# Batch 1's attention turned by VectorE and transfers instead of TensorE, with the last projections and energies moved ahead of its mixing

### What is the reference?

```python
def _L0_xattn_ref(teacher_logits, teacher_features, Wq, bq, Wk, bk):
    query = jnp.einsum('bnc,dc->bnd', teacher_features, Wq) + bq
    key = jnp.einsum('bnc,dc->bnd', teacher_features, Wk) + bk
    energy = jnp.einsum('bnd,bmd->bnm', query, key)
    attention = jax.nn.softmax(energy, axis=-1)
    return jnp.einsum('bln,bmn->blm', teacher_logits, attention)
...
x = x + _L0_xattn_ref(_layernorm(x), ctx_1024, Wq, bq, Wk, bk)
x = x + _L0_ffn_ref(_layernorm(x), gate_w, up_w, down_w, gate_scale, up_scale, down_scale)
```

### What does the change do?

Batch 1 goes the way of batches 2 and 3. The order of the lists of TensorE, VectorE, ScalarE, GpSimd and SyncE is changed with it. The same holds for the layout of batch 1's columns of x, and for the place in memory of the turned blocks (now `attn`, `steps` and half of `hT` for the three batches). Some transfers start from ScalarE's list rather than SyncE's.

```diff
-        attn_blocks = hT[:, 0, :].rearrange("p (j t c) -> p j t c", t=LT, c=32)
-        placed = [steps[:].rearrange("p (i k n) -> p i k n", i=4, k=NT),
-                  hT[:, 1, :].rearrange("p (i k n) -> p i k n", i=4, k=NT)]
+        attn_blocks = [None] + [hT[:, i, :].rearrange("p (j t c) -> p j t c", t=LT, c=32) for i in (0, 1, 0)]
+        placed = [None] + [buf.rearrange("p (i k n) -> p i k n", i=4, k=NT)
+                           for buf in (attn[:].rearrange("p a n -> p (a n)"), steps[:], hT[:, 1, :])]
...
# SyncE
-            load_x(2)
-            sp.dma_start(column[:, 1, :], w_cols[0, :, 1, :]).then_inc(column_landed[1], 16)
             load_weights(6)
+            place_attn(1)
             load_weights(7)
-            place_attn(2)
+            place_attn(2, range(2))
             load_xT(2)
+            place_attn(2, range(2, 4))
             load_weights(8)
             place_attn(3, range(2))
-            load_xT(3)
             load_weights(9)
             load_weights(10)
+            load_xT(3)
...
# VectorE
-            magic_numbers(3)
             invert_sum(1, 0)
             invert_sum(1, 1)
-            add_magic(1)
             invert_sum(1, 2)
             invert_sum(1, 3)
-            subtract_magic(1)
+            round_weights(1)
             x1_rows(0, 1)
+            turn_attn(1)
...
             x1_rows(2, 0)
             turn_rows(0)
+            magic_numbers(8)
             x1_rows(2, 1)
             x_parts(last)
             x_statistics(last)
+            round_weights(7)
             x1_rows(2, 2)
-            round_weights(7)
-            x1_rows(2, 3)
             bound_products()
             magic_numbers(9)
+            x1_rows(2, 3)
+            for k in range(KT):
+                copy_hT_lo(0, k)
             x1_rows(last, 0)
             scale_products()
             add_magic(9)
             magic_numbers(10)
-            for k in range(KT):
-                copy_hT_lo(0, k)
             x1_rows(last, 1)
-            x1_rows(last, 2)
+            subtract_magic(9)
             dve.wait_ge(down_s_landed, 16)
...
+            x1_rows(last, 2)
+            magic_numbers(11)
             x1_rows(last, 3)
-            subtract_magic(9)
-            magic_numbers(11)
...
# ScalarE
-            for k in range(NT):
-                copy_attnT(1, k)
...
+            square_column(1)
+            place_attn()
+            load_column(3)
+            shift_weights(6)
+            for l in range(LT):
+                layernorm(0, l)
+            square_column(2)
+            load_column(4)
+            shift_weights(7)
             square_column(3)
             load_column(5)
-            place_attn()
-            for l in range(LT):
-                layernorm(0, l)
-            shift_weights(7)
             shift_weights(8)
+            place_rows()
             square_column(4)
-            place_rows()
             square_column(5)
             shift_weights(9)
...
# TensorE
             mix(0, 2)
-            mix(0, 3)
-            transpose_attn(1)
-            mix(1, 0)
-            pe.wait_ge(attnT_done, 2 * NT)
             project(3, 0)
             project(3, 1)
-            mix(1, 1)
+            mix(0, 3)
             energies(3)
-            mix(1, 2)
-            mix(1, 3)
-            for b in (2, 3):
+            for b in range(1, NB):
                 for l in range(LT):
                     mix(b, l)
```

More of the change, by code:

```diff
@@ L141, in build_xattn_ffn @@
         e_bank = bank[4:6] + bank[0:2]
-        t_bank = [e_bank, [bank[6], bank[7], bank[2], bank[6]]]
-        mix_bank = [[bank[i] for i in order] for order in ([2, 3, 2, 3], [3, 2, 3, 2], [6, 7, 3, 2], [6, 7, 3, 2])]
+        t_bank = e_bank
+        mix_bank = [[bank[2], bank[3], bank[2], bank[3]]] * 2 + [[bank[6], bank[7], bank[2], bank[3]]] * 2
         acc_bank = bank[0:4]
@@ L177, in build_xattn_ffn @@
         attn_turned = sem("attn_turned")
-        attn_landed = [sem(f"attn_landed{b}") for b in (2, 3)]
+        attn_landed = [None] + [sem(f"attn_landed{b}") for b in range(1, NB)]
         mixed = sem("mixed")
@@ L222, in attn_blocks_of @@
         def attn_blocks_of(b, i, g):
-            return (placed[b - 2][32 * g:32 * (g + 1), i, :, :].rearrange("p k n -> p (k n)"),
-                    attn_blocks[32 * i:32 * (i + 1), 4 * g:4 * (g + 1), :, :].rearrange("p k t c -> p (k t c)"))
+            return (placed[b][32 * g:32 * (g + 1), i, :, :].rearrange("p k n -> p (k n)"),
+                    attn_blocks[b][32 * i:32 * (i + 1), 4 * g:4 * (g + 1), :, :].rearrange("p k t c -> p (k t c)"))
         block = stack.enter_context(nc.Block())
@@ L255, in place_attn @@
             def place_attn(b, groups=range(4)):
-                sp.wait_ge(attn_turned, (b - 1) * NT)
+                sp.wait_ge(attn_turned, b * NT)
+                if b == NB - 1:
+                    sp.wait_ge(attn_landed[b - 1], 16 * 16)
                 for i in groups:
                     for g in range(4):
-                        sp.dma_start(*attn_blocks_of(b, i, g)).then_inc(attn_landed[b - 2], 16)
+                        sp.dma_start(*attn_blocks_of(b, i, g)).then_inc(attn_landed[b], 16)
             sp.dma_start(wT[:, 0:CT, :], wqk[0]).then_inc(wT_landed[0], 16)
@@ L378, in round_weights @@
                 nc.gpsimd.tensor_tensor(w, m, w, ALU.add).then_inc(pool_summed, 1)
+                if t == 5:
+                    ln_factors(0, 1)
                 if t == 8:
@@ L390, in _ @@
             round_weights(5)
-            ln_factors(0, 1)
             ln_factors(2, 0)
@@ L503, in turn_attn @@
                 if b == NB - 1:
-                    dve.wait_ge(attn_landed[0], 16 * 16)
+                    dve.wait_ge(attn_landed[1], 16 * 16)
                 for n in range(NT):
                     dve.wait_ge(attn_done, b * NT + n + 1)
-                    nc.vector.transpose(attn_blocks[:, :, n, :], attn_at[b][:, n, :].rearrange("p (j c) -> p j c", c=32)
+                    nc.vector.transpose(attn_blocks[b][:, :, n, :], attn_at[b][:, n, :].rearrange("p (j c) -> p j c", c=32)
                                         ).then_inc(attn_turned, 1)
@@ L514, in turn_rows @@
                 if b == 0:
-                    dve.wait_ge(attn_turned, 2 * NT)
+                    dve.wait_ge(attn_turned, 3 * NT)
                 for l in range(LT):
@@ L585, in _ @@
                 energy_max(1, n)
-            magic_numbers(3)
             invert_sum(1, 0)
             invert_sum(1, 1)
-            add_magic(1)
             invert_sum(1, 2)
             invert_sum(1, 3)
-            subtract_magic(1)
+            round_weights(1)
             x1_rows(0, 1)
+            turn_attn(1)
             for n in range(NT):
                 energy_max(2, n)
-                if n >= 2:
-                    invert_sum(2, n - 2)
-            invert_sum(2, 2)
+                if n:
+                    invert_sum(2, n - 1)
             x_parts(1)
@@ L603, in _ @@
             turn_attn(2)
+            magic_numbers(3)
             magic_numbers(4)
+            magic_numbers(5)
             x1_rows(0, 3)
[L606 to L613, removed]
             last = NB - 1
@@ L616, in _ @@
                 energy_max(last, n)
-            h_parts(0, 3)
+                if n:
+                    invert_sum(last, n - 1)
+            h_parts(0, 0)
+            invert_sum(last, 3)
+            x1_rows(1, 0)
+            turn_attn(last)
+            for l in range(1, LT):
+                h_parts(0, l)
             h_statistics(0)
-            for n in range(NT):
-                invert_sum(last, n)
+            round_weights(3)
+            x1_rows(1, 1)
+            magic_numbers(6)
+            round_weights(4)
             x1_rows(1, 2)
-            turn_attn(last)
+            x_parts(2)
+            x_statistics(2)
             magic_numbers(7)
@@ L625, in _ @@
             round_weights(6)
-            x_parts(2)
-            x_statistics(2)
-            magic_numbers(8)
             x1_rows(2, 0)
             turn_rows(0)
+            magic_numbers(8)
             x1_rows(2, 1)
@@ L784, in place_attn @@
             def place_attn():
-                act.wait_ge(attn_turned, 2 * NT)
+                act.wait_ge(attn_turned, 3 * NT)
+                act.wait_ge(attn_landed[2], 16 * 16)
                 for i in range(2, 4):
                     for g in range(4):
-                        act.dma_start(*attn_blocks_of(3, i, g)).then_inc(attn_landed[1], 16)
+                        act.dma_start(*attn_blocks_of(3, i, g)).then_inc(attn_landed[3], 16)
             def place_rows():
@@ L806, in copy_attnT @@
                 act.wait_ge(attnT_filled, b * NT + (k + 1))
-                nc.scalar.activation(attnT[:, k, :], t_bank[b][k][:], ACT.Copy).then_inc(attnT_done, 1)
+                nc.scalar.activation(attnT[:, k, :], t_bank[k][:], ACT.Copy).then_inc(attnT_done, 1)
             def copy_qk(b, i):
@@ L811, in copy_qk @@
```

(54 more changed lines are left out.)

### What does the profiler show before the change?

One profiled execution on the slowest core, in us unless ns is written; L12 is line 12 of the kernel. 1 busy time (PEld: TensorE's weight loads), 2 busy tenths in 40 slices (PEclk: granted clock), 3 DMA queues, 4 the chain that ended last, 5 costly groups with the idle time before them and its releaser, 6 DMA issues.

```text
span 343.9 us, 4282 instructions
## 1 busy us (share of the span) xinstructions
PE 338.8 (99%) x1393; PEld 156.2 (45%) x1393; DVE 221.6 (64%) x350; ACT 175.1 (51%) x262; POOL 130.7 (38%) x94
## 2 busy tenths in 40 slices
PE   8999999999999999999999999999999999999995
PEld 6454544444444444444444444444444444444442
DVE  0699998989988888857556427654653553243246
ACT  2578877372865755534477363446723323422230
POOL 1075174075000100106079725805983039970001
PEclk9999999999999999999999999999999999999999
DMA  7999599599342003100000320000013002420003
GB/s 237 421 416 415 178 352 367 174 324 289 129 123 61 0 0 79 44 2 0 1 0 0 74 49 3 0 0 0 0 48 74 0 2 92 185 89 0 2 0 122
DMA packets 13262, 37.40 MB, mean 109 GB/s; under 512 B 2625, under 2 KB 2881, under 8 KB 11457
## 3 DMA queue, kind: packets, MB, share of 16 engines
q1 hardware_dynamic: 11472, 30.56, 25.7%
q10 hardware_dynamic: 1776, 6.69, 6.1%
HBM read 26.75 MB, written 4.19 MB: 90 GB/s over the span
## 4 chain that ended last, share of the span: by engine, by line
PE 97%; DVE 2%; issue 0%; DVEq 0%
PE bank L1097 24%; PE bank L1098 24%; PE bank L1043 16%; PE bank L1107 11%; PE bank L1106 11%; PE bank L990 4%; PE bank L1003 4%; PE bank L1051 1%; PE bank L1018 1%; DVE attnT L747 1%; DVE attnT L742 1%; PE bank L1089 0%; DVE attn L559 0%; DVEq L741 0%
## 5 line engine op out<-in xcount | busy, mean ns | idle before, releaser
L659 DVE SCALAR_TENSOR_TENSOR attn<-bank,scales,attn 128x512 f32<-128x512 f32 x48 | 35.9, 749 | 72.2 <-PE bank L1098 69.6
L929 ACT ACTIVATE steps<-attn 128x512 f16<-128x512 f32 x48 | 30.2, 630 | 86.0 <-DVE attn L659 86.0
L1097 PE MATMUL bank<-hT,gate_q 128*128 128x512 f16 x192 | 72.8, 379 | 0.0
L1098 PE MATMUL bank<-hT,gate_q 128*128 128x512 f16 x192 | 72.8, 379 | 0.0
L1097 PE MATMUL bank<-hT,up_q 128*128 128x512 f16 x192 | 72.8, 379 | 0.0
L1098 PE MATMUL bank<-hT,up_q 128*128 128x512 f16 x192 | 72.8, 379 | 0.0
L1106 PE MATMUL bank<-down_q,steps 128*128 (+1 forms) x192 | 72.8, 379 | 0.0
L1107 PE MATMUL bank<-down_q,steps 128*128 (+1 forms) x192 | 72.8, 379 | 0.0
L664 DVE TENSOR_TENSOR steps<-attn,steps 128x512 f16<-128x512 f32 x48 | 45.5, 949 | 31.3 <-ACT steps L929 31.3
L926 ACT ACTIVATE attn<-bank,scales 128x512 f32<-128x512 f32 x48 | 32.7, 680 | 40.4 <-PE bank L1098 40.4
L340 POOL TENSOR_TENSOR magic<-magic,raw 128x1024 f32<-128x1024 f32 x18 | 44.6, 2475 | 15.0 <-ACT raw L770 13.4
(11 more groups left out here) (94 smaller groups left out, 402.2 us busy)
## 6 DMA issues: line engine op xcount, KB each, us to landing
raw<-in_w_all SPq DMA_DIRECT2D x18, 512.0 KB, 8.2
xT<-in_x_cols SPq DMA_DIRECT2D x4, 1024.0 KB, 10.1
column<-in_w_cols ACTq DMA_DIRECT2D x4, 1024.0 KB, 7.7
ctxT<-ctxT SPq DMA_DIRECT2D x56, 64.0 KB, 2.0
x_all<-in_x_rows SPq DMA_DIRECT2D x3, 1024.0 KB, 13.9
out_x<-x_all SPq DMA_DIRECT2D x12, 256.0 KB, 2.0
column<-in_w_cols SPq DMA_DIRECT2D x2, 1024.0 KB, 20.5
ctxT<-in_ctx_cols SPq DMA_DIRECT2D x7, 256.0 KB, 6.6
```

Of the source, the lines that this page charges most:

```text
L659: nc.vector.scalar_tensor_tensor(fused[:, q, :], gu_bank[q][1][:], col(scales, j * 2 + (IT + q)), silu[:, q, :], ALU.mult, ALU.mult).then_ ...
L929: nc.scalar.activation(f_hi[:, q, :] if hi is None else hi, fused[:, q, :], ACT.Copy).then_inc(f_hi_done, 1)
L1097: mm(dst[:], lhsT, hT_hi[b % 2][:, k, :], start=(k == 0), stop=False)
L1098: t = mm(dst[:], lhsT, hT_lo[b % 2][:, k, :], start=False, stop=(k == KT - 1))
```

### How fast was the old version?

| what | before |
|---|---|
| median of three runs | 346.79 us (346.35 to 347.08) |
| the profiled execution's own time | 345.76 us |
| its span | 343.9 us |
| TensorE busy | 338.8 us (99%) |
| VectorE busy | 221.6 us (64%) |
| ScalarE busy | 175.1 us (51%) |
| granted TensorE clock | 1.00 in all of the span's windows |

### What happened to the run time?

Change in run time: +2.5%.

The changed kernel takes 355.1 us (354.79 to 355.93, four runs), the kernel before 346.57 us beside it. The ratio is 1.0251, with a 95% interval of 1.0231 to 1.0271: 8.5 us slower. The profiled execution took 355.13 us and its span is 353.3 us, against 343.9.

The account below looks back on a forecast made before the run. TensorE was taken to bound the kernel, with 1.8 to 2 us to win; a first down product 0.7 to 2.7 us later, taken as 1.2 us, gave 348.0 us, range 344.9 to 351.0.

Parts of the forecast that it names:

- its sum: First down product 0.7 to 2.7 us later than before, taken as 1.2 us since some of the 13.4 us is slack.
- Where the kernel is bound, and what can be won: TensorE, gapless to the attention's end: dropping batch 1's sixteen transposes wins at most 1.8 to 2 us; added waits cost fully.
- The end of the attention decides: At the norms' bound, behind the last column square: first down product at 98.7 to 100.7 us, 0.7 to 2.7 us later.
- The second term: From the bound to the first down product: VectorE's chain of 13.4 us plus 0.7 us for x1_rows(2, 3).
- The first: ScalarE's last column square: ends one square of 2 us later, at 84.5 to 86.5 us.
- the one added square: On ScalarE: transfers issued ahead of two column squares, not one, so the last square ends 2 us later.
- sixteen more small transfers: Added by the change beside four VectorE transposes of 2.48 us a set; no time was given for their landing.

Follow-up runs that it names:

- two items of the list alone: Changed kernel with the two loads back on SyncE, square_column(2) and shift_weights(6) ahead of batch 3's issues, and column 4's load directly behind column 3's: 354.34 us.

### Why was the prediction wrong?

The prediction was 348.0 us, range 344.9 to 351.0; 355.1 was measured. Slower was forecast and is what came, but the loss is 8.5 us and not the 1.2 us of its sum.

- **Where the kernel is bound, and what can be won.** TensorE's list was said to set the time, with 1.8 to 2 us to win and every added wait paid in full. The gain was there: the transposes, the short wait behind them and the slower product after it had taken 2.06 us, and TensorE had worked without a gap. But the sum held no wait, and two came, 3.38 us ahead of batch 1's first mixing product and 1.87 us ahead of its fourth. With the low clock behind each of them they cost TensorE 10.15 us. Nor were they the only thing in the way. With two loads started 7 us later the first wait was gone and the kernel took 358.2 us, as the same wait then stood ahead of batch 2. With these loads back at their early time it was gone too, and the kernel took 354.1 us. A second chain of nearly the same length lay behind it.
- **The end of the attention decides.** The prediction's step was: the last column square ends one square late, at 84.5 to 86.5 us, VectorE takes up the bound 0.1 us later, and the first down product comes 14.1 us behind that, at 98.7 to 100.7 us. The place was right: in every changed kernel that product followed the bound by 15.1 to 16.7 us, and the rest of the kernel took what it had taken before. The size was not. The square ended at 91.4 us and the product came at 107.48. The second term was near, 15.35 us, with a new wait of 0.98 us for ScalarE's copies of the layer norm in it. The first was short by 5 to 7 us, for two reasons. Behind the starts of batch 3's transfers stand four column squares in ScalarE's list where there were two, and one weight shift more, while the prediction had added one square; so from the first of these starts to the end of the last square it took 25.2 us (66.23 to 91.4) and not 18.8 (63.70 to 82.5). And those starts began 2.5 us later, since they wait for batch 2's transfers to land.
- **The bound does not follow the square alone.** The prediction let one square move the bound by its full length. In the kernel before, VectorE was at its own list when the last square ended at 82.5 us and reached the bound 2.1 us later, so by these rows one square of 1.9 us more would have cost next to nothing:

```profile
82.51 1.95 DVE L524 TENSOR_TENSOR scales_sq<-consts 128x24 f32<-128x24 f32 x1
```

In the changed kernel VectorE's list again came last, at 92.13 us, 0.7 us behind the square. VectorE had stood idle for 7.73 us until batch 1's first mixing product was done. The prediction had this wait at nothing, so that slower came true is in part luck: the one added square by which it was argued would not have made it so.
- **The transfers were not priced.** This is the step that failed first. The prediction counts sixteen more small transfers, but puts their landing, and what moves beside them, at nothing. Loads of 2 MB that SyncE started at 14.6 and 16.2 us now start at 42 us, after 12 us in which the DMA engines were lightly used, and the columns 3 to 5 start at 71.6 us and later, where the first of these three started at 47.3 us before. A block transfer that lands in 2.0 us on idle engines took 7.5 us in batch 1 and up to 11.3 us in batch 2.

**The main cause.** The change puts loads where the block transfers run, and squares with their loads behind the wait for those transfers. Batch 1's late landing holds that batch's first mixing product on TensorE and with it VectorE; batch 2's late landing holds ScalarE and with it the last square. Both chains end at the bound of the norms, which VectorE takes up 7.5 us later (92.13 us against 84.59), and the first down product comes 9.5 us later (107.48 us against 97.97). Two undoings together show it: with the two loads back at their old time and ScalarE's squares and column loads back ahead of batch 3's transfers, the kernel took 350.67 us, 4.4 us of the 8.5 us gone. With the loads back and the 3 MB of columns 3 to 5 left out it took 350.57 us. Neither the loads alone (354.1 us) nor two items of the list alone beside them (354.34 us) did it; the old list without the old loads was not run. The remaining 4.0 us are not settled. In the run with both undone TensorE still waits 3.0 us for a load of xT, 1.8 us for batch 1 and 1.9 us for VectorE. In the run without the three columns VectorE's work from 20 us to the bound is 60.64 us, not more than the 60.96 us before, and what has grown is its idle time there (5.80 us against 3.63) and the time from the bound to the first down product (15.14 us against 13.38). That speaks against VectorE's added transposes as the reason, but no run tested it.

### What carries over to other kernels?

A transfer that replaces work on a full engine has to be priced with everything that moves beside it: look at the share of the DMA engines in the stretch where it would run, and at what the same change moves into that stretch. When an engine's list gets a new wait (here for a landing, ahead of eight issues), list what stands behind it and carry its end forward item by item; what can run in the wait belongs ahead of it. And when two chains meet within a microsecond (here VectorE's list and ScalarE's last square, 0.7 us apart at the bound), removing the wait in one says little until the other is shortened too.

### What did the runs show of the hardware?

- The granted clock fell to 0.50 after TensorE's waits of 3.38 and 1.87 us in the changed kernel. It stayed at 1.00 through a wait of 1.87 us with the two loads started later, and through one of 3.0 us with the loads and ScalarE's list put back; so the length of a single gap did not tell whether it would fall. The Trainium skill, in "TensorE: Matmul & The Clock Gate", section "Part 1: The HAM clock gate (the "warmup" mystery)", knows two levels, 1.2 and 2.4 GHz; the stretches at 0.50 and 1.00 agree.
- Issuing is slow and steady whatever the load: batch 1's sixteen transfers of 64 KB took SyncE 10.1 to 10.2 us in the changed kernel, with the loads later and with them early, while the landing of such a transfer in these runs varied from 2.0 to 12.7 us.
- While ScalarE issues eight transfers it starts no computation: 5.1 to 5.7 us each time in these runs.
